# A convolution kernel with another order of work on VectorE: where statistics, weights, mean and variance stand within a tile

## The diff under test

It changes which units of the statistics are taken at which step (0, 5 and 1 instead of 2 at each), puts them and the low weights ahead of the low half of their step, and moves the low and high weights, the variance and gain, and ScalarE's root to other steps. GpSimd's UP difference now also waits for a low half of two tiles before, and its second tile for the first weights.

```diff
--- before.py
+++ after.py
@@ -59,7 +59,7 @@
 ROW_ORDER = (1, 0)
 NBN = 16
 
-UNIT_STEPS = (2,) * 13 + (3, 3)
+UNIT_STEPS = (0, 5, 1) * 5 + (2,)
 
 WEIGHT_STEP = (8, 5)
 RING = 6
@@ -362,11 +362,15 @@
                 else:
 
                     pool.wait_ge(mixed_ready, 2 * n + 1)
+                    after(pool, lo_ready, PARTS * (n - 2) + UP + 1)
                 nc.gpsimd.tensor_tensor(part_source(n, part), x_rows(n, 2 if part == DOWN else 0), x_rows(n, 1),
                                         ALU.subtract).then_inc(mixed_ready, 1)
 
             nc.gpsimd.memset(average[:], 1.0 / P).then_inc(average_ready, 1)
             for n in range(CHUNKS):
+                if n == 1:
+
+                    pool.wait_ge(weights_ready, 1)
                 mix(n, DOWN)
                 if n % GROUP_CHUNKS == 0:
 
@@ -426,7 +430,7 @@
 
                 if g + 1 < NG and (tile, part) == (GROUP_CHUNKS - 3, UP):
                     average_means(g + 1)
-                if g + 1 < NG and (tile, part) == (GROUP_CHUNKS - 2, DOWN):
+                if g + 1 < NG and (tile, part) == (GROUP_CHUNKS - 2, MID):
                     average_vars(g + 1)
 
                 if part == MID:
@@ -565,18 +569,18 @@
                     m = PARTS * n + part
                     if part == DOWN:
                         copy_half(n)
+                    if part == DOWN and tile == GROUP_CHUNKS - 2 and g + 1 < NG:
+                        take_root(g + 1)
                     if m + LEAD < PARTS * CHUNKS:
                         if (m + LEAD) % PARTS == MID:
                             centre((m + LEAD) // PARTS)
                         high_part(m + LEAD)
-                    if k + 1 < NCH and m % STEPS == WEIGHT_STEP[(k + 1) % GROUP_CH] + 1:
+                    if k + 1 < NCH and m % STEPS == WEIGHT_STEP[(k + 1) % GROUP_CH] + 2:
                         high_weights(k + 1)
                     if part == MID and n >= 1:
                         square_rows(n - 1, 1)
                     if part == UP and n >= 1:
                         square_rows(n - 1, 0)
-                    if part == DOWN and tile == GROUP_CHUNKS - 2 and g + 1 < NG:
-                        take_root(g + 1)
             square_rows(CHUNKS - 1, 1)
             square_rows(CHUNKS - 1, 0)
 
@@ -877,31 +881,31 @@
                 g, tile = divmod(n, GROUP_CHUNKS)
                 for part in range(PARTS):
                     m = PARTS * n + part
+                    next_stats = g + 1 < NG
+                    step = PARTS * tile + part
+                    if next_stats and (tile, part) == (GROUP_CHUNKS - 3, UP):
+                        x_var_parts(g + 1)
                     if part == MID and n >= 1:
                         finish_rows(n - 1, 0, UP)
                     if part == UP:
                         finish_rows(n, 1, DOWN)
+                    if k + 1 < NCH and m % STEPS == WEIGHT_STEP[(k + 1) % GROUP_CH] + 3:
+                        low_weights(k + 1)
+                        mix_weights(k + 1)
+                    if next_stats and step == PARTS * TILES - 1:
+                        edge_stats(g + 1)
+                    if next_stats and part != MID and step < len(UNIT_STEPS):
+                        x_stats(g + 1, sum(UNIT_STEPS[:step]), sum(UNIT_STEPS[:step + 1]))
                     if m + LEAD < PARTS * CHUNKS:
                         low_half(m + LEAD)
-                    if g + 1 < NG:
-                        step = PARTS * tile + part
-                        if step < len(UNIT_STEPS):
-                            if step == PARTS * TILES - 1:
-                                edge_stats(g + 1)
-                            x_stats(g + 1, sum(UNIT_STEPS[:step]), sum(UNIT_STEPS[:step + 1]))
-                        if (tile, part) == (GROUP_CHUNKS - 3, MID):
-                            x_mean_parts(g + 1)
-                        if (tile, part) == (GROUP_CHUNKS - 3, UP):
-                            x_var_parts(g + 1)
-                        if (tile, part) == (GROUP_CHUNKS - 2, DOWN):
-                            x_gain(g + 1)
-                    if k + 1 < NCH:
-                        if m % STEPS == WEIGHT_STEP[(k + 1) % GROUP_CH]:
-                            weight_scale(k + 1)
-                            add_centre(k + 1)
-                        if m % STEPS == WEIGHT_STEP[(k + 1) % GROUP_CH] + 1:
-                            low_weights(k + 1)
-                            mix_weights(k + 1)
+                    if next_stats and (tile, part) == (GROUP_CHUNKS - 3, MID):
+                        x_stats(g + 1, sum(UNIT_STEPS[:step]), sum(UNIT_STEPS[:step + 1]))
+                        x_mean_parts(g + 1)
+                    if next_stats and (tile, part) == (GROUP_CHUNKS - 2, MID):
+                        x_gain(g + 1)
+                    if k + 1 < NCH and m % STEPS == WEIGHT_STEP[(k + 1) % GROUP_CH]:
+                        weight_scale(k + 1)
+                        add_centre(k + 1)
                     if (n, part) == (SIGNS_CHUNK + 1, MID):
                         prepare_signs()
                     if (n, part) == (SIGNS_CHUNK + 2, MID):
```

## The program it belongs to

```python
def _gn(v, G=4, eps=1e-5):                 # v: (8, 8, 1024, 1024)
    g = v.reshape(B_, G, C_ // G, H_, W_)  # groups of two channels
    m = jnp.mean(g, axis=(2, 3, 4), keepdims=True)
    s = jnp.var(g, axis=(2, 3, 4), keepdims=True)
    return ((g - m) / jnp.sqrt(s + eps)).reshape(v.shape)
...
x = x + conv13x13_depthwise(reflect_pad(_gn(x), 6), L0_conv_w)
w = sign-binarised L1_conv_weight times the mean of its absolute values, per output channel
x = x + conv3x3(edge_pad(_gn(x), 1), w) + bias
```

## Where the time went without the edit

| | |
|---|---|
| median of the runs | 646.63 us |
| profiled execution | 642.66 us, span 640.9 us on the slowest core |
| PE busy | 542.3 us (85%), 2914 matmuls |
| DVE busy | 531.2 us (83%), 583 instructions |
| ACT busy | 411.1 us (64%) |
| POOL busy | 154.3 us (24%), 69 instructions |
| finishing step, L771, x64 | 81.4 us, mean 1272 ns |
| statistics, L679, x128 | 79.9 us, mean 666 ns |
| POOL difference, L365, `x<-x`, x32 | 84.9 us, mean 2654 ns |

### Profiler output for the unedited kernel

How to read it: one execution, slowest core, us unless ns; L and a number is a source line. 1 busy time by engine, 2 the same in 40 slices (tenths; PEclk the granted TensorE clock), 3 DMA queues, 4 the chain that set the end, 5 groups by cost and what they waited for, 6 DMA issues and landing times.

```text
span 640.9 us, 8034 instructions; the slowest of 8 cores (627.0 to 640.9 us)
## 1 busy us (share of the span) xinstructions
PE 542.3 (85%) x2914; PEld 238.4 (37%) x2914; DVE 531.2 (83%) x583; ACT 411.1 (64%) x453; POOL 154.3 (24%) x69
## 2 busy tenths in 40 slices
PE   0029898999887999898999999679998998988986
PEld 0013333344333344343444344235444444444443
DVE  4789999799999799999899963768777777777784
ACT  0056667398576496785777884567576675766760
POOL 1045533535435335244454420000000000000000
PEclk9999999799998899999999999689999999999999
DMA  8976989869888779765556656999999999999987
GB/s 251 312 217 172 307 237 237 224 173 269 233 241 250 210 204 265 219 191 162 134 139 177 172 141 154 253 258 329 318 324 308 344 322 313 340 298 329 334 291 232
DMA packets 113132, 158.32 MB, mean 247 GB/s; under 512 B 7373, under 2 KB 86093, under 8 KB 113093
## 3 DMA queue, kind: packets, MB, share of 16 engines
q1 hardware_dynamic: 104160, 124.26, 70.0%
q10 hardware_dynamic: 8933, 33.56, 14.0%
HBM read 77.90 MB, written 67.11 MB: 226 GB/s over the span
## 4 chain that ended last, share of the span: by engine, by line
PE 35%; DMA 26%; DVE 24%; SPq 6%; issue 5%; ACT 3%; DVEq 0%; ACTq 0%
PE acc L397 24%; DMA x<-y 21%; DVE halves L758 7%; PE acc L413 6%; DVE xbn L679 5%; DVE yst L771 4%; SPq L292 4%; DMA x<-in_xb 3%; PE acc L478 3%; DVE yst L847 2%; ACT halves L592 2%; SPq L253 2%; DMA y<-yst 1%; ACT x L597 1%; DVE weights L743 1%
## 5 line engine op out<-in xcount | busy, mean ns | idle before, releaser
L397 PE MATMUL acc<-halves,weights 128*128 128x512 f16 x1152 | 267.8, 389 | 16.3 <-DVE yst L771 9.0
L478 PE MATMUL acc<-x,sign 128*128 128x512 f16 x584 | 179.5, 390 | 24.0 <-ACT x L618 17.2
L397 PEld LDWEIGHTS acc<-halves,weights 128*128 128x128 f16 x1152 | 109.6, 99 | 171.4 <-issue 30.8
L830 DVE TENSOR_TENSOR x<-halves,x 128x2048 f16<-128x2048 f32 (+2 forms) x39 | 84.1, 2157 | 49.2 <-ACT x L597 43.3
L758 DVE SCALAR_TENSOR_TENSOR halves<-x,gain,halves 128x1040 f16<-128x1040 f32 x64 | 111.0, 1735 | 15.5 <-ACT halves L522 15.3
L365 POOL TENSOR_TENSOR mixed<-x 128x1040 f32<-128x1040 f32 x32 | 69.0, 2155 | 191.0 <-DVE halves L758 182.3
L592 ACT ACTIVATE halves<-x,shift_n,gain_y 128x2048 f32<-128x2048 f32 (+1 forms) x35 | 72.5, 2072 | 57.6 <-DMA x<-y 57.5
L539 ACT ACTIVATE square_buf<-yst,unlevel 128x1024 f16<-128x1024 f32 x64 | 73.0, 1140 | 50.1 <-DVE yst L771 50.1
L771 DVE SCALAR_TENSOR_TENSOR yst<-acc,unscale,half 128x1024 f32<-128x1024 f32 x64 | 81.4, 1272 | 13.2 <-issue 5.4
L365 POOL TENSOR_TENSOR x<-x 128x1040 f32<-128x1040 f32 x32 | 84.9, 2654 | 27.0 <-DVE mv L689 24.3
L679 DVE BATCH_NORM_STATS2 xbn<-x 128x6 f32<-128x508 f32 (+1 forms) x128 | 79.9, 666 | 13.4 <-DMA x<-in_xb 13.4
(11 more groups left out here) (83 smaller groups left out, 364.9 us busy)
## 6 DMA issues: line engine op xcount, KB each, us to landing
x<-y SPq DMA_DIRECT2D x73, 512.0 KB, 23.0
y<-yst SPq DMA_DIRECT2D x32, 1024.0 KB, 5.9
x<-in_xb SPq DMA_DIRECT2D x56, 520.0 KB, 6.0
y<-yst ACTq DMA_DIRECT2D x26, 896.0 KB, 11.8
sides<-halves SPq DMA_DIRECT2D x192, 65.0 KB, 3.7
y<-mixed ACTq DMA_DIRECT2D x9, 896.0 KB, 11.8
x<-in_xb SPq DMA_DIRECT2D x8, 585.0 KB, 5.4
bandf<-in_band SPq DMA_DIRECT2D x8, 384.0 KB, 5.1
```

The costliest lines, as they stand in the source:

```text
L397: mm = nc.tensor.matmul(sums(part)[:, a:a + 4, :], wt[k % 2][:, w:w + P], part_rows(src[r])[:, a:a + 4, j:j + J_OUT], start=starts and j = ...
L478: mm = nc.tensor.matmul(out, wt, src[:, c0 + tap - 1:c1 + tap - 1, 1:1 + J_OUT], start=first, stop=last)
L830: nc.vector.tensor_tensor(dst[:, ws, 1, cs, 1:1 + J_OUT], src, dst[:, ws, 0, cs, 1:1 + J_OUT], ALU.subtract).then_inc(ready, 1)
```

## Measured

New time over old: 0.974, so faster.

The changed kernel takes 629.91 us (median of 5 runs, 628.22 to 631.77), against 646.63 us on the same chip: a ratio of 0.974 (95% interval 0.9716 to 0.9763), 16.7 us less. The prediction had 621.5 us and a range of 608 to 636. In the profiled executions the first layer, from the start of its first matmul to that of its last, shrank from a mean of 356.0 us over the eight cores to 340.0 us; what follows it shows no gain (234.3 and 237.6 us; 233.7 to 235.6 us in six further kernels that do not touch it, why it is 3.3 us more in this profile stays open).

What follows compares the result with a forecast made beforehand. The prediction took VectorE, slowed by GpSimd, as the limit from 40 to 340 us: 37 us removable, capped at 33 us by TensorE's pace, about 25 us after discounts, later stages unchanged, giving 621.5 us, range 608 to 636.

Steps and rivals of the forecast that it cites:

- VectorE as the limit, slowed by GpSimd: First layer, 40 to 340 us: VectorE sets the pace; low halves average 1.802 us, not 1.29, beside GpSimd's differences.
- statistics don't suffer and can cover a difference: Statistics seem not to suffer beside GpSimd; five units go behind the low half that releases a tile's first difference.
- holding the second difference back: GpSimd's second difference waits until the next low half is done, covered by a finishing step and one unit; no separate size.
- The sum of 37 us of VectorE time: Removed at most: 53 x 0.51 = 27 us on low halves and 7 x 1.46 = 10 us on weight sums.
- the ceiling and the discount from it: TensorE's pace, about 235 to 264 matmuls per 50 us, caps the gain at 33 us; discounts leave about 25 us.
- The other discounts: Taken off the gain, unpriced singly: late weights of each group's first channel, the root's later wait, denser transfers.
- The strongest way to the slower side: Five-unit bursts (3.3 us) hold back steps TensorE needs in 15 tiles: 50 us against 37 saved, about 660 us; slower 0.04.

## Looking back

### Why the prediction was right in its cause and 8 us off in size

**VectorE as the limit, slowed by GpSimd: right.** The main cause of the 16.7 us is that VectorE's low halves (the float16 remainders that it computes for each part of a tile) and weight sums overlap far less with GpSimd's differences. The number that shows it: with the differences cut to an eighth, the old order took 618.09 us and the new one 616.89 us, where the kernel before took 642.89 us. Where there is no overlap to avoid, the new order gives 1.2 us; where there is, 2.6%. What stays open is a part of some 5 us at most that the places themselves may have, since the new order carries GpSimd's added wait at the second tile, which costs about 3.3 us, and the old one does not.

**That statistics don't suffer and can cover a difference: right.** Two units (`bn_stats` instructions) take 1.27 us beside a difference as without one. With the five units that cover a tile's first difference moved one step later and the waits kept, the kernel took 649.85 us, 1.011 of the kernel before. The low half met the first difference again (2.77 us); part of that loss may come from where the five units then stand.

**That holding the second difference back is part of it: right, and it had more weight than I gave it.** Without GpSimd's added wait ahead of a tile's second difference the changed kernel took 641.65 us (0.9985 of the kernel before). That wait alone, in the old order, took 634.64 us (0.987). So cover without the wait brings 0.15%, the wait without cover 1.3%, both together 2.6%, or 3.1% without the second tile's wait, which the first and third of these kernels carry: each of the two differences of a tile needs cover of its own.

**The sum of 37 us of VectorE time (27 us on low halves, 10 us on weight sums): an upper bound, as it was called, and the change does not free all of it.** The low halves of `x` sources fell to 1.459 us where I had put 1.29: 57 x 0.17 = 10 us stay. A tile's second difference still ends inside the low half behind its cover, by 0.45 us in the tile looked at. The weight sums went to 0.558 us as forecast. The low weights, for which I had no term, rose from 1.391 to 1.678 us, 2.3 us over eight: they now stand behind the finishing step under which the second difference runs, and begin 1.06 us before it ends in the rows below.

**The step that failed: the ceiling and the discount from it.** I took 33 us as what TensorE's pace allows, by counting 264 matmuls per 50 us in all of the 300 us from 40 to 340 us, and 8 us off for losses. With the differences cut to an eighth the old order gained 24.8 us, which is about the whole. TensorE then had 263 to 272 matmuls per 50 us from 90 to 340 us, but from 40 to 90 us only 227, where the kernel before had 209: the ceiling had counted 264 there too. So the "about 25 us" after discounts was the full value, and the losses came off that, 8 us of them. About 3.3 us (± 2.6) are GpSimd's wait at the second tile, which the prediction did not price at all: without it the kernel took 622.36 us, a ratio of 0.9688 against 0.974, and TensorE had 213 matmuls from 40 to 90 us where the changed kernel has 185. The rest, about 4.4 us (0.9688 against the 0.962 of the old order with short differences, times 643 us), I put down to the overlap that remains. How the 8 us divide is not settled: in the new order, with that wait kept, cutting the differences took a further 8.3 us off (0.9611 against 0.974), so the remaining overlap may have cost more, and better places have given some of it back.

**The other discounts: small, one of them real.** I had feared that the weights of a group's first channel come late, that VectorE waits longer for ScalarE's root, and that transfers get denser. The weights do come late. In the changed kernel, at one such place (timeline of GpSimd, VectorE and TensorE):

```profile
134.22 2.04 POOL L366 TENSOR_TENSOR x<-x 128x1040 f32<-128x1040 f32 x1 [1.25 <-DVE halves L762]
...
135.20 1.87 DVE L747 SCALAR_TENSOR_TENSOR weights<-bandf,wgain,weights 128x768 f16<-128x768 f32 x1
...
137.10 0.56 DVE L755 TENSOR_TENSOR weights<-weights 128x768 f16<-128x768 f16 x1
...
137.76 0.59 PE L401 MATMUL acc<-halves,weights 128*128 128x512 f16 x2 [0.79 <-issue]
```

TensorE starts on the new channel 0.1 us after the sum of its weights (137.10 + 0.56), having stood for 0.79 us, which the profile books as "issue". The low weights ahead of it take 1.87 us and not 1.01, since the difference runs until 136.26. That comes three times, 2.3 us in all, and belongs to the overlap that remains: with the differences cut to an eighth, the same order shows no such wait. VectorE's longer wait for the root is there (5.9 us in three times, 0.8 us before), but TensorE shows no wait for VectorE's finishing steps between 90 and 340 us. Transfers got denser: a store of a tile lands in 8.3 us instead of 5.9 us, and TensorE's wait for the side copies between 90 and 340 us is 1.6 us, once (1.3 before).

**The strongest way to the slower side: did not come.** The burst of five units in each of 15 tiles, priced at 50 us, was to hold back steps that TensorE waits for. From 90 to 340 us TensorE waited 1.1 us for VectorE's means and not at all for its finishing steps, where it had been 15.5 us for both, and 2.3 us for late weights.

### What to carry to other kernels

When an instruction of one engine has several durations and not one (1.29, 2.17 and 2.51 us for the low half here), look at what another engine does at that moment. If VectorE and GpSimd meet so, place under each GpSimd pass instructions of VectorE that keep their time beside it, at least as long as the pass, and hold the second pass until it has its own cover. To price the overlap before reordering, shrink the other engine's work to a sliver and keep its waits: what that run gains is about the most that avoiding the overlap can give (3.8% here, of which the new order took 2.6%).

### What the runs showed of the hardware

A stall of TensorE cost more than its own length. The kernel before, the end of such a wait and stretches of 4 us around it:

```profile
112.95 0.58 PE L381 MATMUL acc<-mv,average 128*128 128x1 f32 x2 [2.82 <-DVE mv L689]
...
108.00:112.00 4.00, 2.13 (x13) 0.60 (x10) 3.96 (x7) 3.97 (x4) 0.00 (x0) 1.00 1.19 270
112.00:116.00 4.00, 3.05 (x11) 1.21 (x12) 4.00 (x3) 2.40 (x4) 3.75 (x2) 0.57 0.93 244
116.00:120.00 4.00, 4.00 (x12) 1.47 (x11) 2.68 (x7) 1.24 (x2) 1.11 (x1) 0.57 0.94 265
120.00:124.00 4.00, 4.00 (x26) 1.62 (x24) 2.51 (x3) 0.73 (x1) 1.32 (x1) 1.00 0.89 219
```

TensorE waited 2.82 us for the channel means ahead of 112.95, and its granted clock then read 0.57 in both of the next stretches and 0.50 taken from 113 to 116 alone, the lower of its two levels (1.2 of 2.4 GHz): twelve matmuls in four us where it had had 25. The same came at the next group (0.59 and 0.55 between 204 and 212 us), and a shorter wait was followed by it too: with GpSimd's wait at the second tile taken out, TensorE waited 1.58 us for the means ahead of 109.37, and the clock read 0.57 from 110 to 114 us. By the 50 us stretches before (0.93, 1.00, 0.93, 0.97, 1.00) that is 0.17 x 50 = 8.5 us of full-speed time between 90 and 340 us; after the change the wait for the means is 1.1 us in all and the clock 1.00 in all of them. So if the clock's falls are put down to these waits, which no run isolates, about a third of the 24 us that TensorE lost to VectorE in that stretch (15.5 us of waits and 8.5 us) was clock. The Trainium skill (TensorE: Matmul & The Clock Gate, section "What's actually happening") says that the throttled state is the default and that activity lifts it; the fall behind the wait and the return under load agree.

The slowing went both ways: in the kernel before, the excess was 0.88 us on the low half that started during one difference (2.17 us and not 1.29), and 0.88 us on the difference that started during that low half (2.91 us and not 2.03). Where the difference came first, it kept its time (2.03 us, with a low half of 2.51 us started 0.61 us into it). Whoever looks at one engine alone sees half of it; GpSimd's busy time fell from 154.3 to 131.9 us with the same 69 instructions.
